# An exact top-k search for the flagged heads only, in a register loop, in place of all eight heads

## The diff under test

If rows stay open, a register loop goes over the eight heads. It reads each head's flag word into a register, and for a flagged head alone copies its scores to `again`, strikes there eight rounds of eight, writes over the scores with the mask (1 where struck, 0 elsewhere) and sets the threshold to one. Then, in either case, the eight heads are masked by `keep_above`; its second copy of the code is now shared by both cases. The eight unrolled loops of `keep_struck` are gone.

```diff
@@ -2482,21 +2482,22 @@
                         out=probs[:, r, h, j], in0=scores[:, r, h, j], scalar=threshold[:, r, k:k + 1],
                         in1=probs[:, r, h, j], op0=ALU.is_ge, op1=ALU.mult, accum_out=kept_sum[:, r, k:k + 1]))
 
-                def strike(k):
-                    h, j = divmod(k, HQ)
-                    slow.wait(slow.mark(dve.max(top8[:], scores[:, r, h, j])))
-                    slow.wait(slow.mark(dve.match_replace(scores[:, r, h, j], top8[:], scores[:, r, h, j], STRUCK)))
-
-                def keep_struck(k):
-
-                    h, j = divmod(k, HQ)
-                    with dve.Fori(0, ROUNDS // 2):
-                        strike(k)
-                        strike(k)
-                        slow.restart()
-                    step.mark(dve.scalar_tensor_tensor(
-                        out=probs[:, r, h, j], in0=scores[:, r, h, j], scalar=STRUCK / 2,
-                        in1=probs[:, r, h, j], op0=ALU.is_le, op1=ALU.mult, accum_out=kept_sum[:, r, k:k + 1]))
+                def search_exactly():
+
+                    with dve.Fori(0, HS) as k:
+                        doubted = dve.value_load(head_bits[0:1, r, bass.ds(k, 1)].bitcast(I32), min_val=0, max_val=MOST)
+                        with dve.If(doubted > 0):
+                            row = scores[:, r].rearrange("p h j k -> p (h j) k")[:, bass.ds(k, 1)]\
+                                .rearrange("p u k -> p (u k)")
+                            slow.wait(slow.mark(dve.tensor_copy(again[:], row)))
+                            slow.restart()
+                            with dve.Fori(0, ROUNDS):
+                                slow.wait(slow.mark(dve.max(top8[:], again[:])))
+                                slow.wait(slow.mark(dve.match_replace(again[:], top8[:], again[:], STRUCK)))
+                                slow.restart()
+                            slow.mark(dve.tensor_scalar(row, again[:], STRUCK / 2, None, ALU.is_le))
+                            slow.mark(dve.tensor_copy(threshold[:, r, bass.ds(k, 1)], ones[:, 0:1]))
+                            slow.restart()
 
                 def look_wider(k):
 
@@ -2542,13 +2543,10 @@
                         with dve.If((n & 2 ** k) > 0):
                             look_wider(k)
                     left = count_still()
-                    with dve.If(left < 1):
-                        for k in range(HS):
-                            keep_above(k)
-                    with dve.Else():
-                        step.n = before
-                        for k in range(HS):
-                            keep_struck(k)
+                    with dve.If(left > 0):
+                        search_exactly()
+                    for k in range(HS):
+                        keep_above(k)
                 step.wait(step.n)
                 dve.reciprocal(kept_inv[:, r], kept_sum[:, r]).then_inc(s_inv, 1)
```

## The computation

```python
# x is (32, 256, 512): 32 batches, 256 tokens; 16 heads of 32
scores = jnp.einsum('bhqd,bhkd->bhqk', qn, kn)
scores = scores / temp[:, None, None, :]
kk = max(1, S // 4)                      # 64 of 256
vals, idx = jax.lax.top_k(scores, kk)
w = jax.nn.softmax(vals, axis=-1)
attn = jnp.zeros((B * H * S, S), scores.dtype).at[rows, idx.reshape(-1, kk)].set(w.reshape(-1, kk)).reshape(B, H, S, S)
out = jnp.einsum('bhqk,bhkd->bhqd', attn, v)
```

## The kernel as it stood

| | us |
|---|---|
| median of 3 runs | 3301.02 (3296.74 to 3301.43) |
| the profiled execution | 3297.2 |
| its span in the trace | 3295.4 |
| TensorE busy | 2650.9 (80%) |
| VectorE busy | 2565.4 (78%) |
| ScalarE busy | 2390.0 (73%) |
| GpSimd busy | 1543.7 (47%) |

### Profiler output for the unedited kernel

The page is one execution under the profiler, slowest core; times in us unless marked ns, Lnnn a source line. Parts: engine busy times, 40 slices in busy tenths (PEclk is TensorE's granted clock), DMA queues, the critical chain, the costliest instruction groups (busy, mean ns, idle before and its releaser), DMA issues. The chain is left out here.

```text
span 3295.4 us, 59185 instructions
## 1 busy us (share of the span) xinstructions
PE 2650.9 (80%) x15522; PEld 1555.4 (47%) x15522; DVE 2565.4 (78%) x8550; ACT 2390.0 (73%) x7443; POOL 1543.7 (47%) x2220
## 2 busy tenths in 40 slices
PE   7679899797888788962999887998988889628666
PEld 4345455454544455531555553555554445314443
DVE  4767888787787878877889777888888788878672
ACT  3777889697777777962988786887877778627561
POOL 3444455455544445531555543555555455224332
PEclk9889999899899889985999998999999999859877
DMA  6000000000000000000000000000000000000000
GB/s 237 2 16 22 24 24 25 18 25 11 24 24 21 24 18 12 24 24 0 25 24 25 25 24 21 24 21 21 24 13 23 24 21 24 18 7 18 5 18 13
DMA packets 44694, 81.73 MB, mean 25 GB/s; under 512 B 4411, under 2 KB 12603, under 8 KB 44099
## 3 DMA queue, kind: packets, MB, share of 16 engines
q1 hardware_dynamic: 42594, 70.03, 6.3%
q0 software_dynamic: 1504, 5.77, 0.5%
HBM read 59.01 MB, written 16.78 MB: 23 GB/s over the span
## 5 line engine op out<-in xcount | busy, mean ns | idle before, releaser
L518 POOL TENSOR_SCALAR probs<-probs,kept_inv 128x256 f32<-128x256 f32 x1024 | 502.1, 514 | 1451.9 <-DVE kept_inv L2553 1451.9
L1386 PE MATMUL work_ps<-ident,probs 128*128 128x128 f32 x2072 | 336.8, 300 | 248.1 <-DVE rows L2565 123.6
L2481 DVE SCALAR_TENSOR_TENSOR probs<-scores,threshold,probs 128x256 f32<-128x256 f32 x1008 | 422.9, 483 | 127.6 <-issue 126.5
L834 ACT ACTIVATE unread<-score_ps,neg_guess 128x256 int8<-128x256 f32 x1024 | 474.0, 496 | 15.3 <-PE score_ps L1539 14.1
L2430 DVE TENSOR_SCALAR near<-scores,flip 128x256 int32<-128x256 int32 x1024 | 427.4, 477 | 70.7 <-issue 40.9
L846 ACT ACTIVATE scores<-score_ps,neg_closer 128x256 f32<-128x256 f32 x1024 | 399.9, 497 | 66.9 <-DVE neg_closer L2404 49.3
L876 ACT ACTIVATE probsT<-work_ps 128x512 f32<-128x512 f32 x512 | 301.0, 607 | 187.0 <-PE work_ps L1386 182.8
L1386 PEld LDWEIGHTS work_ps<-ident,probs 128*128 128x128 f32 x2072 | 257.6, 154 | 344.2 <-DVE rows L2565 133.0
L866 ACT ACTIVATE unread<-scores 128x256 int8<-128x256 f32 x1024 | 418.0, 440 | 2.7
L2434 DVE MAX8 nearest<-near 128x8 f32<-128x256 f32 x1024 | 356.6, 406 | 0.0
L485 POOL TENSOR_TENSOR inv_norm<-sumsq,minus_half 128x32 f32<-128x32 f32 x64 | 350.7, 5480 | 5.3
(11 more groups left out here) (188 smaller groups left out, 5161.4 us busy)
## 6 DMA issues: line engine op xcount, KB each, us to landing
x_in<-in_x_dram SPq DMA_DIRECT2D x32, 512.0 KB, 3.7
x_res<-in_x_dram SPq DMA_DIRECT2D x32, 512.0 KB, 3.6
out_dram<-rows SPq DMA_DIRECT2D x32, 512.0 KB, 3.1
c_sb<-in_ctx_dram SPq DMA_DIRECT2D x32, 256.0 KB, 2.7
rows<-in_L_ffn_W_dram SPq DMA_DIRECT2D x8, 512.0 KB, 6.2
gate_t<-in_L_ffn_W_dram SPq DMA_DIRECT2D x3, 512.0 KB, 4.1
v_sb<-in_L_ffn_W_dram SPq DMA_DIRECT2D x3, 512.0 KB, 5.1
w_q<-in_L_attn_Wq_dram POOLq DMA_DIRECT2D x1, 1024.0 KB, 9.8
```

Source lines behind the costliest of these rows:

```text
L518: pool.tensor_scalar(probs[:, s % 2, h, j], probs[:, s % 2, h, j], kept_inv[:, s % 2, n:n + 1], 1.0, ALU.mult, ALU.mult).then_inc(s_pr, 1)
L834: last = act.activation(unread[:, h, j], score_ps[:, j, h], ACT.Sign, bias=neg_guess[:, t, n:n + 1], accum_out=first_sum[:, s % 2, h * HQ ...
L1386: last = pe.transpose(dst[:, n * P:n * P + P], part, ident[:])
L2481: step.mark(dve.scalar_tensor_tensor(out=probs[:, r, h, j], in0=scores[:, r, h, j], scalar=threshold[:, r, k:k + 1], in1=probs[:, r, h, j] ...
```

## Forecast, written ahead of the run

VectorE alone was taken to set the time where the change acts: each search falls from 79.4 to 27 us, 52 us fewer, 104 us for both, less a few us for queued work, giving 3200 us, range 3182 to 3226.

## Timing with the edit

Faster: a run takes 3.5% less time than it did.

| | before | after |
|---|---|---|
| median, us | 3300.41 (3296.74 to 3301.43) | 3182.39 (3181.33 to 3184.17) |
| ratio, 95% interval | | 0.9645 (0.9628 to 0.9662) |
| span in the trace, us | 3295.4 | 3180.2 |
| TensorE busy, us | 2650.9 (80%) | 2643.0 (83%) |
| VectorE busy, us | 2565.4 (78%) | 2460.3 (77%) |

What follows compares the result with a forecast made beforehand.

Steps and rivals of the forecast that it cites:

- The main cause of the gain: In groups whose doubtful head stays open, VectorE's exact search of all eight heads leaves TensorE, ScalarE and GpSimd idle; 79.4 us.
- the time follows the standstill one for one: The wait in the exact search is shared by all engines, so shortening it shortens the span almost one for one.
- One of eight heads was needed: In the first open group only one wider look precedes the search, so seven heads were searched without need; second taken alike.
- The sum of the new search: New search per open group: rounds 11.6 us, copy and mask 0.7, loop over heads 8, masks 3.9, jumps up to 3; 27 us.
- Its least sure term: In the new search: eight passes of the loop over heads, 8 us in all, and up to 3 us for jumps.
- The 104 us forecast for both groups: Exact search in the two open groups: 52 us fewer each time, 104 us for both.
- The step that missed: At the start of each stall the other engines had some work queued, so a few us come off the 104 us.
- The rival: Keep step's masks pay more than 0.9 us more each over 126 runs through changed code and jumps, about 3310 us; slower 0.02.

## Looking back

### Why the prediction was right in time and direction, and which step missed

The prediction was 3200 us with 3182 to 3226 as the range; 3182.39 us was measured, at its very edge. That it still lies inside is luck: one of the four executions, at 3181.33 us, is below the range.

The main cause of the gain is the one it named. In two groups of 128 some rows stay open; there VectorE searched all eight heads exactly, although one head was flagged, and TensorE, ScalarE and GpSimd stood still. From the count of open rows to the reciprocal that releases the others it took 82.7 and 82.4 us, and takes 28.8 and 30.4 us now: 105.9 of the 115.2 us by which the span fell. The rest of the span, outside of these two stretches, is 9.3 us shorter (3130.3 to 3121.0 us). That the number of searched heads does it, and not the new form of the search, is shown by two runs. With the old unrolled code kept and only flagged heads struck, the kernel took 3173.1 us, with stretches of 16.3 and 16.5 us. With the new loop searching all heads it took 3353.0 us, with 115.0 and 116.8 us.

That the time follows the standstill one for one is shown by two pairs of kernels with nearly the same code. Searching all heads in place of the flagged one in the new loop made the two stretches 172.6 us longer and the time 170.6 us. With an extra loop behind each searched head, 37 rounds in it in place of one made the stretches 102.3 us longer and the time 105.3 us.

- "One of eight heads was needed" held: eight rounds per open group are in the trace after, in place of 64.
- The sum of the new search held. It was 27 us from the entry into the search on; without the 3.3 us of entry that the kernel before shows, 25.5 and 27.1 us were measured. Its least sure term, 8 us for the loop over heads and up to 3 us for jumps, came to 9.9 and 11.6 us (issue waits of 11.74 and 1.47 us, and of 7.60 and 7.26 us, less the entry). The 104 us forecast for both groups were 105.9 us.
- The step that missed is the last one: "a few us come off, since the other engines had some work queued". Nothing came off; 9.3 us came on top. There was next to no queued work: in the two stretches of the kernel before, TensorE was busy for 1.1 and ScalarE for 1.5 of the 165.0 us.
- The 9.3 us on top are not a result of the shorter standstill. They stayed when the new code searched all heads (outside of the stretches 11.3 us less than before), and they were absent when the old code searched the flagged head alone (3.6 us more than before). They go with the code. In the rows they are the net of several terms: the passes of `search` that make `near` were busy for 12.2 us less (427.4 to 415.2 us), but all of VectorE outside of the stretches for only 4.8 us less (2442.5 to 2437.7 us); the reciprocal at the end of `keep_top` waited 21.0 us less (54.0 to 33.0 us), but other waits grew. Which term carries the gain, and why the new code comes out ahead, was not isolated and stays open.
- The rival, that changed code and its jumps cost the other groups as much as the search gives, did not come true for this change: the ordinary masks have 7.2 us more of issue idle outside of the open groups. But the effect exists, at less than half of the 113 us (0.9 us at each of 126 masked groups) that the rival needed, and not in the masks. A loop added behind each searched head, which ran for one round in two groups only, made the kernel 45 us slower than the changed one (3227.6 us against 3182.4 us), of which 28.8 us are visible as longer waits behind the turn of the loop over batches (41.2 to 70.0 us).

### What to carry to other kernels

A rare slow path is priced by its standstill and not by its share of busy time: look for windows in which all engines but one show zero, and take the gain one for one from there. Restrict such a path to what was flagged, and compare a register loop with unrolled code that tests a mask already in a register: here the latter took 12.5 to 13.9 us less for each open group. When a kernel with much control flow is changed, compare the stretches that the change doesn't touch as well, since edits to rarely run code moved them over a range of 84 us of some 3130 us here.

### What the runs showed of the hardware that was not expected

The wait behind the backward jump of the loop over batches depends on code elsewhere that hardly ever runs: over all turns it is 41.2 us in the changed kernel, 28.8 us with the search left out, and 70.0 us with a loop added that runs in two groups only. At one and the same turn VectorE waited 3.59 us in the changed kernel and 5.75 us with the added loop. The Trainium skill, page "Runtime: NRT & Kernel Launch", section "Instruction fetch mechanics", says that a taken branch to a target outside of the fetched window must first fetch the target's page; the waits behind the jumps here agree with that, but no run here shows which page a jump fell into.

VectorE's four passes of `near`, over 256 elements each, took 1.34 us where a two-input sum of GpSimd began 1.15 us behind their start, and 3.21 us where it began 0.20 us behind it, while the four MAX8 passes beside the sum took 1.39 us. The Trainium skill, page "GPSIMD Engine Reference", section "Specifications", lists the two engines' memory interfaces as shared, with contention for VectorE instructions that read two inputs or run in a mode with two ports; the trace agrees in that one kind of pass is stretched beside GpSimd and the other is not. No run here shows in which mode the stretched passes ran.
